# A Perceiver layer on one core: float32r keys and values, experts in two halves, and a new order of work

## The chip, the cores and the metric

The kernel runs on one core of a Trainium2 chip. The metric is the device time of one execution in microseconds (us): the median of three runs of the kernel before is 357.58 us (356.61, 357.58 and 358.7).

## The reference, cut to what matters

Sixteen batches of 64 rows and 256 columns go through three residual sublayers, each behind a layer norm:

```python
x = x + xattn(layernorm(x), ctx)   # differential cross attention to 256 context rows, 8 heads of two halves,
                                   # softmax(q1 k1) - lambda * softmax(q2 k2), per-head normalisation, Wo
x = x + attn(layernorm(x))         # layer 0: causal attention with latent keys/values; layer 1: local attention
                                   # over a window of 64; both with RMS norm, rotary positions, q and k norm
x = x + ffn(layernorm(x))          # per group of 16 rows each of 64 expert slots picks the row with the largest
                                   # logit; relu(row @ f1 + bias) @ f2; added back to the picked row
```

The picks and the softmax are sharp, so the products that lead to them need float32 accuracy, and the kernel keeps it.

## The kernel before, in words

The batches make 8 tiles of 128 rows (two batches each). A tile passes five stages: t0 (norm, queries, keys), t1 (values, cross attention), t2 (cross output, norm, self layer 0), t3 (self layer 1), t4 (norm, logits, choice, selection). `whole_pipeline` runs 12 turns; turn n works on stage t0 of tile n, t1 of tile n-1, ... t4 of tile n-4. In turns 4 to 7 all five stages are in work; turns 8 to 11 drain the pipeline, with one stage less each. Each engine has its own `turn`, a list of steps written out by hand in the order in which that engine does them, with waits on semaphores between them; no planner runs on the chip. After the pipeline all experts are worked on at once (lines 1296 to 1341): f1 for the 64 slots of all groups, bias on VectorE, relu on ScalarE, f2, copies to SBUF, 64 transposes on TensorE, copies again, and 32 products with the stored choice that put the rows back.

Lines that the steps touch: `keys` (L982) and `values` (L990) multiply the context by float32 weights. `max_scores` (L1011) multiplies the rounded parts of queries and keys, VectorE's `largest` (L708) takes the row maxima, `turn_maxima` (L1017) turns them. `scores` (L1028, L1035) adds the maxima and three products of float32r parts (upper with upper, upper with lower, lower with upper). `cross_probs` (L399) is the exponential. `cross_values` (L1050) multiplies the probabilities by values, and by ones for their sums, in two key chunks each. `cross_spread` (L1055) averages the squares, `cross_out` is an L976 product with `xo_w`. `self_scores` (L1077 mask, L1082 products), `self_values` (L1093), `self_out` (L976 with `o_w`) belong to the self layers. `q_masked` (L771) and `queries_masked` (L699) write four masked copies of the queries. `select` (L1119) picks rows with the one-hot matrix `perm_bd`, in upper and lower float32r parts, `selected` (L475) copies them out. Experts: f1 L1304, f2 L1318, copies L952 and L633, transposes L1331, placing L1340, addition L959, store L313. POOL does the rotary sines (L337) and the lower parts of queries and rows (L346, L356).

All loads are on SP's queue, in the order of the listing. Tile n's context waits until `values` of tile n-1 are through; f1 (4 MB) goes out behind tile 1's context, f2 (4 MB) behind tile 2's.

Of the kernel before, what the change touches and what calls it, by code (L numbers as in the profile page):

```python
# [13 lines left out]
P = 128  # L14
# [34 lines left out]
C_EPS = C_GPAR + TG  # L49
# [8 lines left out]
def constants():  # L58
# [13 lines left out]
    c[:, C_GRP:C_GRP + TG] = (p // GT)[:, None] == np.arange(TG)  # L72
    c[:, C_GPAR:C_GPAR + TG] = (p // SLOTS)[:, None] == np.arange(TG) % 2
# [14 lines left out]
STAGES = 5  # L88
ROOM = {
    "probs0": 0, "scores0": 6, "probs1": 1, "scores1": 2, "probs2": 2, "scores2": 0,  # L90
    "probs3": 0, "scores3": 6, "values_of": 5, "sums": 4, "spread": 0, "cross_out": 0,
# [3 lines left out]
    "xf_t": 3, "logits": 1, "perm_t": 5, "sel0": 3, "sel1": 1, "xn_t": 1,  # L95
    "queries": 2, "keys0": 1, "keys1": 5, "values0": 4, "values1": 1, "max0": 6,
    "max1": 6, "max2": 2, "max3": 2, "nm_t": 6,
    "fold": 4,
# [4 lines left out]
def perceiver_layer(nc, x, ctx_t, xq, xk, xv, xo, lam, norms, gq, kvd_t, kv_up, go, lqkv, lo_w,  # L103
                    ctrl, f1, f2, fbias, const, const_h, out):
    with ExitStack() as es:
# [9 lines left out]
        xq_w, xk_w, xv_w, xo_w = (sb(n, [P, DC, D]) for n in ("xq_w", "xk_w", "xv_w", "xo_w"))  # L115
# [17 lines left out]
        inter = f1_room[:, :].rearrange("p (q d) -> p q d", d=D)  # L133
        sel_t = sel_room[:, :].rearrange("p (c s g) -> p c s g", c=DC, s=SLOTS)
        inter_t = sel_room[:, :].rearrange("p (c g s) -> p c g s", c=DC, g=GROUPS)
# [10 lines left out]
        inner = room[:, 0:SP * GROUPS].rearrange("p (q g) -> p q g", g=GROUPS)  # L146
# [16 lines left out]
        ctx_s = sb("ctx_s", [P, DC, RB * SC])  # L163
# [5 lines left out]
        xn = sb("xn", [P, D])  # L169
        xn_t = sb("xn_t", [P, DC, P])  # L170
# [4 lines left out]
        v_x = sb("v_x", [P, RB * SCC, D])  # L175
# [26 lines left out]
        rec = per_layer("rec", [P, SUB])  # L202
        xf = sb("xf", [P, D])
# [5 lines left out]
        perm_bd = sb("perm_bd", [P, TG, SLOTS], F32R)[:, :, :]  # L209
# [14 lines left out]
        def bc(ap, n):  # L224
# [6 lines left out]
          inner_mm bias_done inner_done inter_mm interT_a interT_v tr_mm inter_a inter_v scat_mm y_done  # L231
          s_hT_mm1 s_hT1 h_sq1 h_rs1 s_qkv_mm1 s_raw1 s_rotc1 s_rots1 s_sq1 s_vbd1 s_ss1 s_rn1 s_rot1 s_qk1
          s_qkT_mm1 s_qkT1 s_qbd1 s_sc_mm1 s_probs1 s_pv_mm1 s_o21 s_o2T_mm1 s_o2T1 s_wo_mm1 s_x3 s_mv s_rstd s_xf
          s_xfT_mm s_xfT s_lg_mm s_perm s_permT_mm s_pbd s_permm s_xfhi s_xflo s_sel_mm s_sel s_hT_mm0 s_hT0 h_sq0
          h_rs0 s_qkv_mm0 s_raw0 s_rotc0 s_rots0 s_sq0 s_vbd0 s_ss0 s_rn0 s_rot0 s_qk0 s_qkT_mm0 s_qkT0 s_qbd0
          s_sc_mm0 s_probs0 s_pv_mm0 s_o20 s_o2T_mm0 s_o2T0 s_wo_mm0 h_second c_st_mm c_probs c_pv_mm c_sum_mm
          c_sums c_scaled c_z c_att c_squares c_dz c_var_mm c_xlog c_xrstd c_y c_xo_mm c_x2 c_mv c_rstd h_first k_mv
          k_rstd k_xn k_xnT_mm k_xnT k_q_mm k_qf k_qup k_qhi k_qrest k_qlo k_key_mm k_khi0 k_klo0 k_khi1 k_klo1
          k_val_mm k_vx k_max_mm0 k_nmax k_max_mm1 k_max_mm2 k_max_mm3 k_nmparts k_nmT_mm k_nm""".split()
        S = {n: sem(n) for n in names}  # L240

        def passed(engine, name, tile, of=1, at=1):

            if tile >= 0:
                engine.wait_ge(S[name], of * min(tile, TILES - 1) + at)
# [5 lines left out]
        def whole_pipeline(turn, after=None):  # L251

            for n in range(TILES + STAGES - 1):
                turn(*[n - i if 0 <= n - i < TILES else None for i in range(STAGES)])
                if after and n in after:
                    after[n]()
# [128 lines left out]
        def _(act):  # L385
# [92 lines left out]
            def turn(t0, t1, t2, t3, t4):  # L478
# [49 lines left out]
                if t3 is not None:  # L528
                    h_log(1)
# [863 lines left out]
```

## Time and profile before

| what | value |
|---|---|
| runs | 356.61, 357.58, 358.7 us |
| the profiled execution's own time | 360.46 us |
| its span, first to last instruction | 358.7 us |
| TensorE busy / weight loads / VectorE / ScalarE / POOL | 326.3 / 232.6 / 224.9 / 182.9 / 66.3 us |
| mean granted TensorE clock | 0.957 |

TensorE's busy time includes overlap: matmuls are pipelined, so one that is listed with 0.39 us may be followed by the next 0.23 us after its start. What a group of products costs TensorE is read from the start of its first to the start of what comes next. A granted clock of 1.00 is 2.4 GHz, 0.50 is 1.2 GHz.

### The profile page before, as it was taken

The numbers are of one execution on the slowest core, as the hardware profiler recorded it, in microseconds if no ns is written. First come the engines' busy times: TensorE is split into PE (matmuls) and PEld (weight loads), VectorE is DVE, ScalarE is ACT, GpSimd is POOL, SyncE is SP. The second block draws the span as 40 slices with busy tenths as digits, with TensorE's granted clock in tenths as the row PEclk, the third lists the DMA queues.
The fourth block names the chain that finished last, engine by engine and source line by source line (L and its number), as shares of the span: only waits on it lengthen the run. The fifth ranks groups of instructions, "written<-read, shape, count | busy, mean of one in ns | idle before, by whom it ended". The sixth has DMA issues, their size and how long they took to land.

```text
span 358.7 us, 9231 instructions
## 1 busy us (share of the span) xinstructions
PE 326.3 (91%) x3899; PEld 232.6 (65%) x3908; DVE 224.9 (63%) x542; ACT 182.9 (51%) x450; POOL 66.3 (18%) x108
## 2 busy tenths in 40 slices
PE   0989899999999999999999999999995968679986
PEld 0676675775777577657775777577672544359984
DVE  1855955856676576757685667667656654124776
ACT  2234383576349444844583557346566352214762
POOL 1302111320332122213121312132113020000000
PEclk9999999999999999999999999999999895559999
DMA  7949096010010002000100010000000000000003
GB/s 233 316 135 386 13 308 224 0 60 2 2 61 3 2 0 60 3 2 2 58 5 2 0 60 3 2 0 3 2 2 0 2 0 2 1 2 3 4 0 119
DMA packets 14313, 18.65 MB, mean 52 GB/s; under 512 B 1088, under 2 KB 13888, under 8 KB 14016
## 3 DMA queue, kind: packets, MB, share of 16 engines
q1 hardware_dynamic: 14272, 18.06, 15.3%
q8 instruction: 31, 0.51, 0.6%
q14 instruction: 10, 0.08, 0.1%
HBM read 17.01 MB, written 1.05 MB: 50 GB/s over the span
## 4 chain that ended last, share of the span: by engine, by line
PE 84%; DVE 8%; ACT 4%; DMA 2%; issue 1%; SPq 1%; DVEq 0%
PE bank L976 12%; PE bank L1050 9%; PE bank L982 7%; PE bank L1035 7%; PE bank L990 6%; PE bank L1082 5%; PE bank L970 5%; PE bank L1093 5%; PE bank L1318 4%; PE bank L1119 3%; PE bank L1028 3%; PE bank L1011 3%; PE bank L1304 3%; PE bank L1000 2%; PE bank L1077 2%; PE bank L1331 2%
## 5 line engine op out<-in xcount | busy, mean ns | idle before, releaser
L708 DVE TENSOR_REDUCE nmax<-bank 128x4 f32<-128x1024 f32 x32 | 38.2, 1220 | 13.1 <-PE bank L1011 13.0
L337 POOL TENSOR_TENSOR rot_s<-raw,cst 128x160 f32<-128x160 f32 x32 | 20.9, 674 | 71.8 <-ACT raw L444 71.8
L982 PE MATMUL bank<-ctx_s,xk_w 128*128 128x512 f32 x64 | 31.8, 625 | 0.0
L990 PE MATMUL bank<-xv_w,ctx_s 128*128 128x256 f32 x128 | 30.6, 382 | 1.0 <-DVE qkv_w L670 1.0
L462 ACT ACTIVATE probs<-bank 128x1024 f32<-128x1024 f32 x16 | 16.4, 1025 | 23.3 <-PE bank L1082 23.3
L990 PEld LDWEIGHTS bank<-xv_w,ctx_s 128*128 128x128 f32 x128 | 23.5, 190 | 4.2 <-DVE qkv_w L670 1.1
L976 PE MATMUL bank<-qkv_w,hn_t 128*128 128x384 f32 x64 | 24.5, 506 | 0.9 <-ACT hn_t L429 0.9
L771 DVE TENSOR_SCALAR q_bd<-q_t,cst 128x256 f32<-128x256 f32 x64 | 20.9, 398 | 5.6 <-ACT q_t L456 5.6
L465 ACT COPY hn_t<-bank 128x256 f32<-128x256 f32 x16 | 5.9, 373 | 34.7 <-PE bank L1100 34.7
L1093 PEld LDWEIGHTS bank<-v_bd,probs 128*64 128x64 f32 x512 | 16.9, 143 | 7.1 <-issue 3.8
L1035 PE MATMUL bank<-q_hi,k_hi 64*128 64x256 f32 x128 | 20.6, 319 | 0.0
L346 POOL TENSOR_TENSOR q_lo<-room,cst 128x256 fp32r<-128x256 f32 x32 | 20.5, 670 | 0.2
L982 PEld LDWEIGHTS bank<-ctx_s,xk_w 128*128 128x128 f32 x64 | 11.9, 198 | 12.2 <-issue 10.0
L1082 PE MATMUL bank<-q_bd,room 64*64 64x256 f32 x256 | 19.3, 418 | 0.0
L1093 PE MATMUL bank<-v_bd,probs 128*64 128x34 f32 x512 | 18.6, 230 | 0.8 <-ACT probs L462 0.8
L350 POOL TENSOR_TENSOR room<-room 128x256 f32<-128x256 f32 x8 | 5.8, 727 | 72.0 <-ACT room L408 72.0
L970 PE MATMUL bank<-cst,turn_r 128*128 128x128 f32 x64 | 13.8, 298 | 5.8 <-DVE turn_r L760 5.8
L754 DVE TENSOR_REDUCE qk_ss<-turn_r 128x20 f32<-128x320 f32 x16 | 7.8, 486 | 16.7 <-ACT turn_r L447 16.7
L976 PE MATMUL bank<-o_w,hn_t 128*128 128x256 f32 x64 | 17.7, 406 | 0.5 <-ACT hn_t L465 0.5
L1035 PE MATMUL bank<-q_lo,k_hi 64*128 64x256 f32 x128 | 18.0, 278 | 0.0
L1035 PE MATMUL bank<-q_hi,k_lo 64*128 64x256 f32 x128 | 17.9, 277 | 0.0
L779 DVE RECIPROCAL rec<-bank 128x16 f32<-128x16 f32 x16 | 4.1, 254 | 22.1 <-PE bank L1093 22.1
(143 smaller groups left out, 751.2 us busy)
## 6 DMA issues: line engine op xcount, KB each, us to landing
ctx_s<-in_ctx_t SPq DMA_DIRECT2D x16, 256.0 KB, 2.9
f_room<-in_f SPq DMA_DIRECT2D x1, 4096.0 KB, 15.6
f_w<-in_f SPq DMA_DIRECT2D x1, 4096.0 KB, 16.8
out<-x_all SPq DMA_DIRECT2D x8, 128.0 KB, 1.9
x_all<-in_x SPq DMA_DIRECT2D x1, 896.0 KB, 9.7
csth<-in_const_h SPq DMA_DIRECT2D x1, 672.0 KB, 6.9
sel_room<-in_lqkv SPq DMA_DIRECT2D x1, 384.0 KB, 6.1
xk_w<-in_xk SPq DMA_DIRECT2D x1, 256.0 KB, 2.8
```

The lines of the kernel that those rows point to most:

```text
L337: last = g.tensor_tensor(rot_s[l][:, :, to], src[:, :, fr], sin, ALU.mult)
L346: last = g.tensor_tensor(q_lo[:, :, :, j, :], q_rest, rows, ALU.mult)
L708: v.tensor_reduce(nmax[:, 4 * i:4 * i + 4], two_banks(f"max{i}").rearrange("p v (a s) -> p (v a) s", a=2), AX, ALU.max, negate=True).then_ ...
L771: last = v.tensor_scalar(q_bd[l][:, :, :, j, :], q_t[l][:, :, :, :], cst[:, C_ROW4 + j:C_ROW4 + j + 1], None, ALU.mult)
L970: last = tr(dst[:, c * P:c * P + P], src[:, c * P:c * P + P], ident)
L976: last = mm(dst, lhs_t[:, c, :], w[:, c, :], start=(c == 0), stop=(c == DC - 1))
L982: last = mm(one_bank(f"keys{m}"), xk_w[:, c, m * P:m * P + P], ctx_s[:, c, :], start=(c == 0), stop=(c == DC - 1))
L990: last = mm(one_bank(f"values{b}")[:, s * D:s * D + D], ctx_s[:, c, o:o + P], xv_w[:, c, :], start=(c == 0), stop=(c == DC - 1))
L1035: last = mm(dst[:, hv, s * SC:s * SC + SC], kk[rows, c, k0:k0 + P], qq[rows, c, b, :, :].rearrange("p j t -> p (j t)"), start=False, stop= ...
L1050: last = mm(dst[32 * r:32 * r + 32, o:o + P], w, pr[:, r // 2, p0:p0 + P], start=(s == 0), stop=(s == SCC - 1))
L1082: last = mm(dst[b * T:b * T + T, hv, c * D:c * D + D], k_t[l][rows, c, b * T:b * T + T], q_bd[l][rows, c, b, :, :].rearrange("p j t -> p ( ...
L1093: last = mm(one_bank(f"self_of{l}")[head % 2 * T:head % 2 * T + T, o:o + RB * (HD + 1)], pr[:, g % 2, p0:p0 + T], v_bd[l][:, g, :, :].rear ...
```

## The change

- A float32 product is replaced by three float32r products for keys (all tiles but the first, whose keys stay whole) and values: weights and context are split into an upper part (ScalarE: `key_weights_upper`, `value_weights_upper`, `ctx_upper`) and a lower part (POOL: `..._lower`, `ctx_lower`).
- The sums of probabilities: VectorE adds the two key chunks (`halves_summed`), TensorE then makes four products with ones instead of eight.
- The self mask and the selection are made on halves of the array (64 rows each).
- Masked copies of the queries are written by one VectorE instruction out of PSUM; ScalarE's copy of the turned queries goes, as does its copy of the plain queries. The self values are spread by ScalarE instead of VectorE.
- The experts are worked on in two parts, A (tiles 0 to 3) and B (tiles 4 to 7). Part A is put among the last turns. f2's product is turned around (rows of slots by columns of f2), VectorE's 32x32 transpose replaces TensorE's transposes and copies, and `scatter` places rows with choices that POOL spreads (`choice_spread`).
- Stage t0 now holds all four `max_scores` and the values too. The first two turns and everything from turn 7 on are written out step by step (`first_turns`, `last_turns`); the turns between have a new order. PSUM banks are dealt out anew.
- TensorE multiplies zeros or the mask in places where it waits (50 small products at the start, `kept_warm` near the end).
- Loads: context of tile n goes out when its lower part for tile n-1 is done; the last 20 of f2's 32 rows wait for the last cross values (their room holds weights and context before).

```diff
+        sel_parts = [sel_room[:, i * 4096:(i + 1) * 4096] for i in range(2)]
+        spare = f2_w[:, 12:SP, :].rearrange("p q d -> p (q d)")
+        xk_hi, xk_lo, xv_hi, xv_lo = (sb(n, [P, DC, D], F32R) for n in ("xk_hi", "xk_lo", "xv_hi", "xv_lo"))
+        ctx_hi, ctx_lo = (sb(n, [P, DC, RB * SC], F32R) for n in ("ctx_hi", "ctx_lo"))
...
-                sp.wait_ge(S["k_val_mm"], 2 * (tile - 1) + 2)
+                sp.wait_ge(S["k_ctx_lo"], tile)
...
-                    sp.dma_start(f2_w[:, :, :], f2.rearrange("(q p) d -> p q d", p=P)).then_inc(S["w_f"], 16)
+                    sp.dma_start(f2_w[:, 0:12, :], f2.rearrange("(q p) d -> p q d", p=P)[:, 0:12, :]).then_inc(S["w_f"], 16)
+            sp.wait_ge(S["c_pv_mm"], 32)
+            sp.dma_start(f2_w[:, 12:SP, :], f2.rearrange("(q p) d -> p q d", p=P)[:, 12:SP, :]).then_inc(S["w_f"], 16)
...
+            def ctx_lower():
+                for c in range(DC):
+                    for b in range(RB):
+                        s = slice(b * SC, b * SC + SC)
+                        last = g.tensor_tensor(ctx_lo[:, c, s], ctx_s[:, c, s], ctx_hi[:, c, s].bitcast(F32), ALU.subtract)
+                last.then_inc(S["k_ctx_lo"], 1)
...
+            def ctx_upper():
+                a.copy(ctx_hi[:, :, :], ctx_s).then_inc(S["k_ctx_hi"], 1)
+            def values_spread(l):
+                for b in range(RB):
+                    rows = slice(b * T, b * T + T)
+                    last = a.activation(v_bd[l][rows, :, b, 0:HD], heads(raw[l][rows, QK:QKV]), ACT.Copy, scale=hrs[l][rows, 0:1])
...
+            def halves_summed(i):
+                p = probs[ROOM[f"probs{i}"]]
+                v.tensor_tensor(halves[i % 2], p[:, :, 0:SC], p[:, :, SC:2 * SC], ALU.add).then_inc(S["c_half"], 1)
             def q_masked(l):
-                for j in range(REP):
-                    last = v.tensor_scalar(q_bd[l][:, :, :, j, :], q_t[l][:, :, :, :], cst[:, C_ROW4 + j:C_ROW4 + j + 1], None,
-                                           ALU.mult)
-                last.then_inc(S[f"s_qbd{l}"], 1)
+                shape = [P, DC * RB, REP, T]
+                v.tensor_tensor(q_bd[l][:, :, :, :, :].rearrange("p c b j t -> p (c b) j t"),
+                                one_bank(f"q_t{l}")[:, 0:D].rearrange("p (u t) -> p u t", t=T).unsqueeze(2).broadcast_to(shape),
+                                cst[:, C_ROW4:C_ROW4 + REP].unsqueeze(1).unsqueeze(3).broadcast_to(shape),
+                                ALU.mult).then_inc(S[f"s_qbd{l}"], 1)
+            def slots_to_rows(part, x):
+                to = slot_out[part][:, :, 64 * x:64 * x + 64].rearrange("p m (d e) -> p d m e", e=2)
...
+                v.transpose(to, src).then_inc(S["e_t"], 1)
...
+            def keys(m):
+                for c in range(DC):
+                    for w, s in ((xk_hi, ctx_hi), (xk_lo, ctx_hi), (xk_hi, ctx_lo)):
+                        last = mm(one_bank(f"keys{m}"), w[:, c, m * P:m * P + P], s[:, c, :],
+                                  start=(c == 0 and w is xk_hi and s is ctx_hi), stop=(c == DC - 1 and s is ctx_lo))
             def values(b):
...
-                        last = mm(one_bank(f"values{b}")[:, s * D:s * D + D], ctx_s[:, c, o:o + P], xv_w[:, c, :],
-                                  start=(c == 0), stop=(c == DC - 1))
+                        for x_part, w in ((ctx_hi, xv_hi), (ctx_hi, xv_lo), (ctx_lo, xv_hi)):
+                            last = mm(one_bank(f"values{b}")[:, s * D:s * D + D], x_part[:, c, o:o + P], w[:, c, :],
...
             def cross_values(i, summed):
+                if summed:
+                    for r in range(4):
+                        last = mm(dst[32 * r:32 * r + 32, o:o + P], ones[:, :], halves[i % 2][:, r // 2, r % 2 * P:r % 2 * P + P],
+                                  start=True, stop=True)
...
             def self_scores(l):
-                for hv in range(2):
-                    mm(dst[:, hv, :], ident_h, mask_h, start=True, stop=False, skip_group_check=True)
+                for b in range(RB):
+                    for hv in range(2):
+                        rows = slice(hv * HALF, hv * HALF + HALF)
+                        mm(dst[b * T:b * T + T, hv, :], ident_h[rows, rows], mask_h[rows, :], start=True, stop=False,
+                           skip_group_check=True)
...
+            def select():
+                for c in range(DC):
+                    for part in (xf_hi, xf_lo):
+                        for v in range(2):
+                            rows = slice(v * HALF, v * HALF + HALF)
+                            last = mm(two_banks("sel")[:, v, c * 256:c * 256 + 256], part[rows, c * P:c * P + P],
+                                      perm_bd[rows, :, :].rearrange("p g s -> p (g s)"),
...
+            def expand(part, j):
+                dst = one_bank(f"f1{'AB'[part]}{j}")
+                for r in range(4):
+                    for h in range(2):
+                        for c in range(DC):
+                            for a in range(2):
+                                slot, at = 16 * r + 4 * j + 2 * h + a, 16 * r + 4 * j + 2 * a + h
+                                last = mm(dst[a * FF:a * FF + FF, (2 * r + h) * 32:(2 * r + h) * 32 + 32],
+                                          f1_w[:, c, slot * FF:slot * FF + FF], sel_t[part][:, c, at, :],
+            def contract(part, j):
+                dst = two_banks(f"f2{'AB'[part]}{j}")
+                for h in range(2):
+                    for r in range(4):
+                        for a in range(2):
+                            last = mm(dst[32 * r:32 * r + 32, a, h * D:h * D + D], inner[part][a * FF:a * FF + FF, j, r, h, :],
+                                      f2_w[a * FF:a * FF + FF, 8 * r + 2 * j + h, :], start=True, stop=True)
+            def scatter(n):
+                rows = slot_out[n // 4][:, :, :].rearrange("p m (d e) -> p m e d", e=2)
+                for e in range(2):
+                    for odd in range(2):
+                        for j in range(4):
+                            g = n % 4 * TG + 2 * j + odd
+                            last = mm(one_bank(f"out{n}")[32 * j:32 * j + 32, e * P:e * P + P],
+                                      perm_spread[n][:, 2 * odd + e, 2 * j:2 * j + 2, :].rearrange("p g t -> p (g t)"),
+                                      rows[:, g // 2, g % 2, :], start=(odd == 0), stop=(odd == 1))
...
+                expand(1, 0)
+                expand(1, 1)
+                pe.wait_ge(S["e_re"], 5)
+                pe.wait_ge(S["e_y"], 4)
+                contract(1, 0)
+                expand(1, 2)
+                pe.wait_ge(S["e_re"], 6)
+                contract(1, 1)
+                expand(1, 3)
+                pe.wait_ge(S["e_re"], 7)
+                contract(1, 2)
+                pe.wait_ge(S["e_re"], 8)
+                contract(1, 3)
+                pe.wait_ge(S["e_px"], 8)
+                pe.wait_ge(S["e_t"], 8)
+                scatter(5)
...
```

## Rows read from the trace of the kernel before

**Rows 1.** The page, the chain that ended last: shares of the span by engine

```profile
PE 84%; DVE 8%; ACT 4%; DMA 2%; issue 1%; SPq 1%; DVEq 0%
```

**Rows 2.** Busy time by stretch: stretch, its length, busy us of each engine, granted clock, DMA

```profile
0.00:35.40 35.40, 26.36 (x283) 18.41 (x283) 17.87 (x40) 12.09 (x22) 6.30 (x20) 1.00 0.80 269
...
165.40:200.50 35.10, 34.94 (x409) 24.26 (x409) 24.15 (x63) 19.94 (x54) 8.21 (x12) 1.00 0.05 17
...
265.50:287.70 22.20, 16.84 (x145) 10.64 (x145) 14.41 (x41) 11.81 (x38) 4.39 (x6) 0.92 0.00 1
287.70:305.50 17.80, 12.59 (x81) 8.00 (x81) 8.57 (x23) 7.15 (x21) 2.88 (x4) 0.73 0.00 1
305.50:319.40 13.90, 8.24 (x19) 4.21 (x18) 3.21 (x9) 3.81 (x9) 0.72 (x1) 0.50 0.00 1
319.40:358.70 39.30, 34.63 (x640) 32.63 (x640) 22.81 (x32) 18.54 (x24) 0.00 (x0) 0.95 0.09 29
```

**Rows 3.** The timeline of TensorE in turn 7: start us, us, engine, line

```profile
168.00 1.89 PE L990 MATMUL bank<-xv_w,ctx_s 128*128 128x256 f32 x8
169.72 0.38 PE L970 MATMUL bank<-cst,h 128*128 128x128 f32 x2
...
182.56 0.28 PE L1035 MATMUL bank<-q_lo,k_hi 64*128 64x256 f32 x2
182.68 0.29 PE L1035 MATMUL bank<-q_hi,k_lo 64*128 64x256 f32 x2
...
183.25 0.65 PE L1050 MATMUL bank<-probs,ones 128*32 128x128 f32 x16
183.82 0.44 PE L970 MATMUL bank<-cst,turn_r 128*128 128x128 f32 x2
...
190.60 0.61 PE L1077 MATMUL bank<-csth 128*128 128x512 bf16 x2
191.13 1.11 PE L1082 MATMUL bank<-q_bd,room 64*64 64x256 f32 x16
...
196.46 0.50 PE L1119 MATMUL bank<-perm_bd,xf_hi 128*128 128x512 f32 x1
196.79 0.39 PE L1119 MATMUL bank<-perm_bd,xf_lo 128*128 128x512 f32 x1
197.02 1.88 PE L982 MATMUL bank<-ctx_s,xk_w 128*128 128x512 f32 x4
198.74 0.38 PE L1100 MATMUL bank<-cst,q_t 128*128 128x128 f32 x2
```

**Rows 4.** The start: the first tile's keys on TensorE

```profile
10.57 4.68 PE L982 MATMUL bank<-ctx_s,xk_w 128*128 128x512 f32 x8
```

**Rows 5.** Groups by line, with mean ns; durations by line (min/median/max ns)

```profile
L708 DVE TENSOR_REDUCE nmax<-bank 128x4 f32<-128x1024 f32 x32 | 38.2, 1220 | 13.1 <-PE bank L1011 13.0
L704 DVE TENSOR_TENSOR k_lo<-bank,k_hi 128x512 fp32r<-128x512 f32 x16 | 11.0, 685 | 1.2 <-ACT k_hi L423 1.2
L952 DVE COPY sel_room<-bank 128x512 f32<-128x512 f32 x8 | 10.5, 1310 | 4.8 <-PE bank L1318 4.8
...
L699 DVE TENSOR_SCALAR q_hi<-room,cst x32: 345/350/819, 11.6 to 219.9; 128x256 fp32r<-128x256 f32 x32
L337 POOL TENSOR_TENSOR rot_s<-raw,cst x32: 515/526/1017, 49.6 to 293.7; 128x160 f32<-128x160 f32 x32
```

**Rows 6.** The timeline at the end: the last tile's cross output, experts, store

```profile
268.31 1.13 PE L976 MATMUL bank<-xo_w,att 128*128 128x256 f32 x4 [0.53 <-DVE att L735]
...
319.47 9.43 PE L1304 MATMUL bank<-sel_room,f_room 128*64 128x64 f32 x256 [0.72 <-issue]
...
328.83 14.51 PE L1318 MATMUL bank<-room,f_w 64*128 64x64 f32 x256
...
351.92 3.66 PE L1340 MATMUL bank<-f_room,perm_m 128*32 128x256 f32 x64
...
352.63 3.45 DVE L959 TENSOR_TENSOR x_all<-bank,x_all 128x256 f32<-128x256 f32 x8 [0.34 <-PE bank L1340]
```

More of the change, by code:

```diff
@@ L235, in perceiver_layer @@
[L235 to L239, printed above, removed]
+          xk_parts
@@ L240, in perceiver_layer, with passed, whole_pipeline @@
         S = {n: sem(n) for n in names}
-        def passed(engine, name, tile, of=1, at=1):
-            if tile >= 0:
-                engine.wait_ge(S[name], of * min(tile, TILES - 1) + at)
+        def passed(engine, name, count):
+            if count > 0:
+                engine.wait_ge(S[name], count)
         block = es.enter_context(nc.Block())
         PARTS = [(b, c) for b in range(RB) for c in range(DC)]
-        def whole_pipeline(turn, after=None):
-            for n in range(TILES + STAGES - 1):
+        def whole_pipeline(first_turns, turn, last_turns):
+            first_turns()
+            for n in range(FIRST, LAST):
@@ L358, in turn @@
             def turn(t0, t1, t2, t3, t4):
+                if t0 is not None:
+                    pool.wait_ge(S["k_ctx_hi"], t0 + 1)
+                    ctx_lower()
                 if t3 is not None:
+                    x_and_h(t3)
                     pool.wait_ge(S["s_raw1"], t3 + 1)
@@ L807, in choice_kept @@
[L807 to L816 removed]
+                shape = [P, TG // 2, 4, 16]
@@ L864, in turn @@
                     qk_sums(1)
+                if t1 is not None:
+                    dve.wait_ge(S["c_probs3"], t1 + 1)
+                    dve.wait_ge(S["c_sum_mm"], 4 * t1 + 2)
+                    halves_summed(3)
+                if t3 is not None:
                     dve.wait_ge(S["s_rots1"], t3 + 1)
@@ L965, in _, with kept_warm @@
             tr = nc.tensor.transpose
+            def kept_warm(room, n):
+                for _ in range(n):
+                    mm(one_bank(room), ident_h, mask_h, start=True, stop=True)
             def turned(dst, src):
@@ new lines, in select @@
+            def select():
+                for c in range(DC):
+                    for part in (xf_hi, xf_lo):
[3 more added lines that the diff above has]
+                                      perm_bd[rows, :, :].rearrange("p g s -> p (g s)"),
+                                      start=(part is xf_hi), stop=(part is xf_lo))
+                last.then_inc(S["s_sel_mm"], 1)
@@ L1334, in _ @@
[L1334 to L1342 removed]
+                    pe.wait_ge(S["c_xrstd"], 2 * t0 - 1)
@@ L1345 @@
+                    values(0)
+            pe.wait_ge(S["presets"], 8)
+            for _ in range(50):
+                mm(one_bank("xn_t")[:, 0:P], nm_parts[:, :], nm_parts[:, :], start=True, stop=True)
+            pe.wait_ge(S["w_cst"], 16)
+            whole_pipeline(first_turns, turn, last_turns)
 _LAYOUT = ["x", "ctx_t", "xq", "xk", "xv", "xo", "lam", "norms", "gq", "kvd_t", "kv_up", "go", "lqkv", "lo_w",
```

1888 lines of the change are left out of this document (1453 added, 435 removed), and 12 rows, old and new, of the table ROOM.

## The prediction

> **What bounds the kernel now.** I read the chain that ended last first: TensorE holds 84% of it [rows 1], so the question of every stretch is what keeps TensorE waiting. The busy time by stretch answers it [rows 2]. The reader is to see three kernels in one: in a full turn (165.4 to 200.5 us) TensorE is busy for 34.94 of 35.10 us, VectorE for 24.15, ScalarE for 19.94 and POOL for 8.21, so there the sum of the products is the time; in the first 35.4 us TensorE idles for 9.0 us, with loads and the first tile's chain ahead of it; in the last three turns (265.5 to 319.4) it idles for 5.4, 5.2 and 5.7 us and is granted 0.92, 0.73 and 0.50, because one tile's chain goes through all engines; and behind them come the experts, 39.3 us. Then I read TensorE's timeline in turn 7, start to start, for the price of each group [rows 3], the start [rows 4], VectorE's prices [rows 5] and the end [rows 6].
>
> **The sum** is made against the profiled execution: span 358.7 us, its own time 360.46, and the median of the runs 357.58, 0.8% lower. I carry the difference over to the median. Two runs of this kernel can't tell less than 0.5% from no change.
>
> **Products that become cheaper** [rows 3]. Keys: one half costs 1.72 us (197.02 to 198.74). A whole-array float32r product of 512 columns takes 0.23 (196.79 to 197.02); six make 1.38, a gain of 0.34, fourteen times: 4.8. Values: 1.72 (168.00 to 169.72) for one batch. Two float32r products of 256 columns on half the rows, each with its own weights, run side by side in 0.12 (182.56 to 182.68); I take 0.12 for a whole-array one, so twelve are 1.44, a gain of 0.28, sixteen times: 4.5. Sums: sixteen records in 0.57 (183.25 to 183.82) become eight, 0.29; 32 times 0.28: 9.0. Mask: 0.53 (190.60 to 191.13) for two; four quarter-array ones side by side, 0.27 if they overlap as the quarter products behind them do, 0.53 if not; I take 0.26, and 13 of the 16 lie ahead of the last tile's cross output: 3.4. Selection: 0.56 for each half of the columns (196.46 to 197.02), 1.12 in all; four pairs at 0.12 and the 0.10 that the first one costs more: 0.6. Gain 0.5, four times ahead of that point: 2.0. Sum 23.7; in a full turn 3.4 of 35.1.
>
> **Who takes the work, and its cover.** VectorE adds four `halves_summed` a tile, 128x512, nearest L704 with 0.685 [rows 5]: 2.7 us a turn; the masked copies in one instruction, the self values to ScalarE and the smaller one-hot matrix give back 2.1. So 24.8 of about 32. ScalarE, by estimate from pieces of like size: the upper context 1.0, the self values 1.0, less the copies of turned queries 0.75: 21.2. POOL: four `ctx_lower` of 0.8 (L337: 0.53 for 160 columns [rows 5]), less one subtraction: 10.5. All have room, but sums now wait for VectorE behind ScalarE, and the queues are in order; I put 0.35 us of new waits into each of six turns: 2.1. Nothing is charged for: `choice_spread` on POOL (idle at the end [rows 2]); the 50 zero products (about 5 us ahead of the queries, which wait for their weights anyhow; without that cover 1 to 2 us); context loads, which go out earlier; and the late rows of f2, 2.5 MB behind the last cross values, wanted some 20 us later.
>
> VectorE's additions read both inputs from SBUF, as does `ctx_lower`, and the trace shows what such meetings with POOL cost: L699 takes 0.35 us and up to 0.82, L337 0.53 and up to 1.02 [rows 5]. The Trainium skill (SBUF — State Buffer, Who interferes with whom) says that a VectorE instruction with two SBUF inputs and a POOL one that reads SBUF share a port pair, and that the second is held until the first ends. By that rule, which the two rows bear out in size, every addition could be held once.
>
> **The front** gives something back. The first keys start at 10.57 [rows 4], two wholes end at 14.3, four maxima of 1.22 [rows 5] at about 20.5, and the scores start at 22. VectorE then has, ahead of the first cross output, four additions, the second tile's four maxima (4.9) and some 8 us of small pieces, foldings of weights among them: 15.5 us from 25.5, when the first probabilities are there. So turn 2 starts at 42. Before, turn 1 ended at 35.4, and 3.7 us of values and maxima of tile 1 have been moved in front of that line: 39.1. The front is 2.9 later although 3.0 us of the gains above fall in it: 5.9 to be taken off. From below it is 0, if VectorE's pieces fit into its waits.
>
> **The last turns.** Part A's `expand` is put in front: its 128 products are as many as all of f1 has now, with half the columns. The experts' stretch has 32.63 us of weight loads in 34.63 [rows 2], so I count loads: 256 records in 9.43 [rows 6] give 2.35 for one `expand`; by columns alone it would be 1.2. I take 2.2, so 8.8 for part A. So the point that was the last cross output at 268.31 [rows 6] comes at 268.3 - 23.7 + 8.8 + 5.9 + 2.1 = 261.4. From there to the first expert product took 51.2 (to 319.47). Taken off: 2.5 for the clock in the last stretch (8.24 us of TensorE at 0.50 [rows 2], partly on the chain), 1.5 in the one before, 1.2 for the queries' copy and the selection, if `kept_warm` holds the clock; and 2.5 because `cross_out` now stands ahead of the older tiles' self values and outputs and its norm runs beside them. Contracting and scattering of part A, 7 us, go into the idle 16. So 43.5.
>
> **Experts, part B.** Four `expand` 8.8; four `contract`: L1340 has 64 records of 256 columns in four strips in 3.66 [rows 6], so 32 records with both row halves at work take 0.9, without that 1.8; three stand between the expands, and the last one waits for bias and relu: ends at 12.7. Then four transposes of 128x1024 out of PSUM, for which no row exists: from below L708, 1.22 for as many elements; from above twice L952, 2.62, a copy that writes single elements far apart [rows 5]. I take 1.4, near L708, since the new writes go in pairs: 5.6. Four `scatter` at 0.9, one addition (3.45/8 [rows 6]), and 2.6 from the last addition's end at 356.1 to 358.7: 25.0 in place of 39.2.
>
> The skill (SBUF — State Buffer, Door 1: The DMA port swizzle) says that two accesses in one 16-byte line go at full pace and that stepping on to another line each time costs. By it the pairs would be as cheap as L708, 0.7 us less on the sum; the trace agrees on the costly side, L952.
>
> **Sum:** 261.4 + 43.5 + 25.0 = 329.9, that is 28.8 less, and 357.6 - 28.8 gives **329 us**.
>
> **The rivals.** (A) VectorE and POOL set the turn: every addition is held by a `ctx_lower` piece (0.8 each, 3.2 a turn), the sums come late, the next maxima with them, and the turn stays near 35. For it: VectorE at 24.8 + 3.2 of 32 in a strict order, with TensorE behind it twice a turn. Against: in turns of 35.1 its 11 us of slack never stopped TensorE [rows 2]. Price: 3.05 in four full turns and about 1.5 in two: +15, 344 us. (B) The order by hand is better than I read it: no front loss, no new waits, 2.5 more off the chain: 318 us. (C) Slower: float32r products with whole 128-row operands run at float32's pace, two columns' time each, so that the split buys nothing (the change then doesn't do what it says). A product of 512 columns would take 0.43, a quarter of 1.72; the keys 12 x 0.43, 2.4 us a tile more than I count, the values as much: 36 us, 365. It decides once a 512-column product takes over 0.40. Against it stands L1119's 0.23 in this trace [rows 3]. (D) The transposes cost far more than any copy: at 2.62 they give 334, within my range; the gain is gone at about 5 us each if the four of part A hold up the chain as well. Nothing in the rows speaks for that.
>
> **How the numbers follow.** Forecast 0.69, A 0.15, B 0.10, C 0.03, D beyond its bound 0.03. The range holds forecast, A and most of B: from 315 (B with cheap transposes and an `expand` of 1.9) to 346 (A with transposes at 2.62); `contract` without overlap (+3.6) and `expand` at 2.35 lie inside. Faster by over 0.5%: the forecast, A and B, 0.94; slower: C and most of D, 0.05; the same 0.01.
>
> **What would show it.** Right: full turns of about 32 us with TensorE busy over 31; L990's products 0.12 apart, the keys' 0.23; sums half as long; TensorE idle at the end of the front with VectorE as releaser; a granted clock near 1.00 up to the last selection; four transposes in a row of 1.2 to 1.6 us and some 25 us from the first part-B expert product to the end. Wrong: a turn of 35 with waits for `halves` or maxima (A); L990's products 0.2 apart (C); transposes of several us (D); or a drain in which part A's work stands in front of the last tile's own steps, so that the 43.5 grow again towards 51.

## The result, and the profile after

The changed kernel takes 310.28 us (median of 4 runs, 310.03 to 310.73) against 357.1 for the kernel before beside it (354.97 to 358.7): a ratio of 0.869, 95% interval 0.865 to 0.874. The profiled execution has a span of 308.3 us at a mean granted clock of 0.989. The prediction said 329.0 with a range from 315 to 346. The sign was right and the size was not: the change brought 47 us, not 29.

The page of the changed kernel, the chain that ended last: TensorE still holds nearly all of it, as in [rows 1].

```profile
PE 80%; DVE 8%; ACT 8%; DMA 2%; issue 1%; SPq 1%; DVEq 0%
```

The busy time by stretch of the changed kernel (columns as in [rows 2]), cut where TensorE begins a turn, and at the steps that the prediction's sum was cut at:

```profile
0.00:39.64 39.64, 33.85 (x354) 27.40 (x354) 26.12 (x50) 16.98 (x30) 14.84 (x33) 0.96 0.87 299
...
153.26:183.53 30.27, 30.07 (x398) 24.44 (x398) 25.23 (x54) 20.88 (x54) 9.66 (x15) 1.00 0.06 19
...
213.07:242.51 29.44, 29.44 (x589) 24.66 (x588) 18.20 (x44) 19.12 (x52) 5.33 (x9) 1.00 0.29 91
242.51:283.68 41.17, 37.82 (x543) 24.84 (x541) 32.34 (x65) 25.01 (x73) 15.04 (x25) 1.00 0.04 12
283.68:308.30 24.62, 17.08 (x512) 14.48 (x512) 8.38 (x13) 1.67 (x4) 1.66 (x3) 0.93 0.09 29
```

The reader is to see that a full turn takes 30.27 us where it took 35.06 (the stretch of 35.10 in [rows 2] is cut a little wider), with TensorE busy for all but 0.2 of it both times. So nothing was won or lost in waits there: the products themselves take 4.8 us less in each full turn, and the prediction had 3.4. At 242.51 TensorE is through with the turn of the last tile's cross output. In the kernel before that point was the cross output itself, at 268.31 [rows 6], and the prediction put it at 261.4; in the changed kernel the cross output comes sooner, at 235.10, with older tiles' self values and outputs and one `expand` behind it. I compare at 242.51, where about the same work is done. From there to the first expert product of part B it is 41.2 us (43.5 predicted), and from that to the end 24.6 (25.0). Of the 21.6 us by which the span is shorter than the predicted 329.9, 2.4 lie in the front (39.6 for 42), 16.5 in the turns, 2.3 and 0.4 behind them; how the 16.5 and the 2.3 divide depends on where that point is taken.

TensorE's timeline in a full turn of the changed kernel (start us, us, engine, line), to be read from start to start:

```profile
132.63 0.43 PE L1884 MATMUL bank<-f_w,ones 128*32 128x128 f32 x8
132.87 0.62 PE L1892 MATMUL bank<-room,f_w 128*32 128x128 f32 x16
133.31 0.40 PE L1884 MATMUL bank<-f_w,ones 128*32 128x128 f32 x8
133.52 0.62 PE L1892 MATMUL bank<-probs,f_w 128*32 128x128 f32 x16
...
135.74 0.40 PE L1816 MATMUL bank<-ctx_hi,xk_lo 128*128 128x512 f32 x1
135.97 0.40 PE L1816 MATMUL bank<-ctx_lo,xk_hi 128*128 128x512 f32 x1
...
137.79 1.04 PE L1796 MATMUL bank<-cst,turn_r 128*128 128x128 f32 x8
138.58 0.48 PE L1816 MATMUL bank<-ctx_hi,xk_hi 128*128 128x512 f32 x1
...
140.15 0.41 PE L1921 MATMUL bank<-csth 64*64 64x512 bf16 x4
140.39 1.09 PE L1927 MATMUL bank<-q_bd,room 64*64 64x256 f32 x16
...
145.09 0.28 PE L1826 MATMUL bank<-xv_hi,ctx_lo 128*128 128x256 f32 x1
145.21 0.28 PE L1826 MATMUL bank<-xv_hi,ctx_hi 128*128 128x256 f32 x1
```

The prices that the prediction took for the new products hold: keys 0.23 apart, values 0.12. But look at what the change leaves as it was. Sixteen records of cross values take 0.44 (132.87 to 133.31), where sixteen records of the same shape took 0.57 in [rows 3]; eight transposes of queries and keys take 0.79 (137.79 to 138.58), where two took 0.37 (183.82 [rows 3] to 184.19) three times a turn, and 0.28 once. The kernel before again, with the end of those two transposes and with sixteen records whose next group has their own shape:

```profile
181.14 0.64 PE L1050 MATMUL bank<-room,v_x 128*32 128x128 f32 x16
181.60 0.62 PE L1050 MATMUL bank<-room,ones 128*32 128x128 f32 x16
...
184.19 0.32 PE L1050 MATMUL bank<-probs,v_x 128*32 128x128 f32 x4
```

Added up over a full turn, the changed products gain 2.9 us (keys 0.59, values 0.31, sums 1.19, mask 0.38, selection 0.45; 3.4 predicted), the maxima's products, which now wait a little, take 0.25 more (1.53 and 1.78), and so those that the change does not touch gain about 2.1. That gain had no term in the sum. What these groups have that is new is their neighbours.

### The profile page after: what moved, and what is told of

Its sections match the earlier page's. It is cut to its first block, busy times and chain, and to the rows that moved or that the text cites. A ratio compares the mean times of both kernels' runs of the same rounds, so it can differ in the third digit from the quotient of the medians.

```text
span 308.3 us, 9814 instructions
## 1 busy us (share of the span) xinstructions
PE 289.7 (94%) x4263; PEld 229.8 (75%) x4263; DVE 227.1 (74%) x458; ACT 182.2 (59%) x464; POOL 92.5 (30%) x152
## 4 chain that ended last, share of the span: by engine, by line
PE 80%; DVE 8%; ACT 8%; DMA 2%; issue 1%; SPq 1%; DVEq 0%
PE bank L1802 14%; PE bank L1826 8%; PE bank L1871 8%; PE bank L1816 6%; PE bank L1980 5%; PE bank L1938 5%; PE bank L1892 5%; PE bank L1796 4%; PE bank L1864 3%; PE bank L1847 3%; PE bank L1884 3%; ACT v_bd L577 2%; PE bank L2002 2%; PE bank L1836 2%; DMA f_w<-in_xq 2%; PE bank L1967 2%
## 5 line engine op out<-in xcount | busy, mean ns | idle before, releaser
L373 POOL TENSOR_TENSOR ctx_lo<-f_w,ctx_hi 128x256 fp32r<-128x256 f32 x32 | 22.5, 733 | 29.2 <-ACT ctx_hi L539 29.2
L1160 DVE TENSOR_TENSOR f_w<-probs 128x512 f32<-128x512 f32 x24 | 18.5, 773 | 11.3 <-PE bank L1884 7.1
L515 ACT ACTIVATE probs<-bank 128x1024 f32<-128x1024 f32 x24 | 24.4, 1020 | 2.5 <-PE bank L1871 1.8
L1826 PE MATMUL bank<-xv_hi,ctx_hi 128*128 128x256 f32 x64 | 20.6, 323 | 1.0 <-ACT room L527 0.5
L1230 DVE TENSOR_TENSOR q_bd<-bank,cst 128x1024 f32<-128x1024 f32 x16 | 19.1, 1220 | 2.7 <-PE bank L1796 2.7
L1826 PE MATMUL bank<-xv_lo,ctx_hi 128*128 128x256 f32 x64 | 18.8, 294 | 0.0
L1826 PE MATMUL bank<-xv_hi,ctx_lo 128*128 128x256 f32 x64 | 18.7, 292 | 0.0
L1980 PEld LDWEIGHTS bank<-sel_room,f_room 128*64 128x64 f32 x512 | 15.5, 138 | 2.0 <-issue 1.6
L545 ACT COPY f_w<-bank 128x512 f32<-128x512 f32 x16 | 9.3, 582 | 12.5 <-PE bank L1826 12.5
L1980 PE MATMUL bank<-sel_room,f_room 128*64 128x32 f32 x512 | 16.3, 223 | 0.1
```

The costliest lines, as they stand in the source:

```text
L373: last = g.tensor_tensor(ctx_lo[:, c, s], ctx_s[:, c, s], ctx_hi[:, c, s].bitcast(F32), ALU.subtract)
L515: a.activation(probs[ROOM[f"probs{i}"]][:, :, :], two_banks(f"scores{i}"), ACT.Exp, scale=HD ** -0.5).then_inc(S[f"c_probs{i}"], 1)
L1160: v.tensor_tensor(halves[i % 2], p[:, :, 0:SC], p[:, :, SC:2 * SC], ALU.add).then_inc(S["c_half"], 1)
L1230: v.tensor_tensor(q_bd[l][:, :, :, :, :].rearrange("p c b j t -> p (c b) j t"), one_bank(f"q_t{l}")[:, 0:D].rearrange("p (u t) -> p u t", ...
L1826: last = mm(one_bank(f"values{b}")[:, s * D:s * D + D], x_part[:, c, o:o + P], w[:, c, :], start=(c == 0 and x_part is ctx_hi and w is xv_ ...
L1980: last = mm(dst[a * FF:a * FF + FF, (2 * r + h) * 32:(2 * r + h) * 32 + 32], f1_w[:, c, slot * FF:slot * FF + FF], sel_t[part][:, c, at, : ...
```

## The experiments

**Is it the order?** The kernel before, regrouped, and the changed kernel, mixed.

```
# kernel before: TensorE, every turn
-cv(1,sum) q1 cv(1) q0 xf cv(2,sum) k1 cv(2) k0 cv(3,sum) logits cv(3)
+cv(1,sum) q1 q0 k1 xf k0 cv(1) cv(2,sum) cv(2) cv(3,sum) cv(3) logits
-    "k_t0": 2
+    "k_t0": 7
```

> The kernel before, with the order of some TensorE instructions altered in every turn: the transposes of queries and keys and of the final rows stand in one block ahead of the cross values, which then follow each other, with the logits behind them; the bank of k_t0 is another. No product is added, dropped or changed. The theory of neighbours expects seven changes of kind fewer per full turn and the transposes at their side-by-side price: 0.6 to 1.0 us per turn over about seven turns, so a ratio of 0.985 (0.979 to 0.989) to the kernel before. The rival of fixed prices expects 1.000 within 0.004, or above it where a moved wait bites.

Measured: 354.3 us, ratio 0.985 (0.980 to 0.989); a full turn 33.95 us in place of 35.06. The timeline of that kernel shows where (start us, us, engine, line):

```profile
147.02 0.87 PE L970 MATMUL bank<-cst,turn_r 128*128 128x128 f32 x6
147.73 0.38 PE L970 MATMUL bank<-cst,xf 128*128 128x128 f32 x2
...
148.26 0.64 PE L1050 MATMUL bank<-probs,v_x 128*32 128x128 f32 x16
148.72 0.62 PE L1050 MATMUL bank<-probs,ones 128*32 128x128 f32 x16
149.16 0.62 PE L1050 MATMUL bank<-probs,v_x 128*32 128x128 f32 x16
```

The cross values are now 0.44 apart, as in the changed kernel, and not one product is other than before (one of them writes to another bank). So order alone is worth 1.1 us per full turn.

```
# changed kernel: TensorE, middle turns
-q1 k1 q0 k0 (8 transposes), keys(1) (6 products)
+one transpose, one product of keys(1), one transpose, ...
```

> The changed kernel, with nothing but the order of some TensorE instructions altered: in the five middle turns the eight transposes of the queries and keys of the two self layers, which stand side by side, alternate one by one with the six products of keys(1), which follow them. Same instructions, same operands, same number. The theory of neighbours (a product pays some 0.085 us more where the one ahead of it has another kind of operand or another array shape) sees about 46 more such changes in the five turns and so expects about +3.9 us: 314.2, within 313.4 to 315.5, with the group of transposes and keys some 0.8 us longer per full turn. The rival (each product has its own price, and the changed kernel gained because its products wait less) expects no change: 310.3 within 0.6.

Measured: 314.27 us, turns of 31.29 in place of 30.27. The number is the expected one, but the timeline refuses the reason:

```profile
139.45 0.27 PE L2395 MATMUL bank<-cst,turn_r 128*128 128x128 f32 x1
139.48 0.48 PE L2386 MATMUL bank<-ctx_hi,xk_hi 128*128 128x512 f32 x1
139.79 0.27 PE L2395 MATMUL bank<-cst,turn_r 128*128 128x128 f32 x1
...
140.49 0.38 PE L2395 MATMUL bank<-cst,turn_r 128*128 128x128 f32 x2
142.09 0.41 PE L1921 MATMUL bank<-csth 64*64 64x512 bf16 x4 [1.23 <-ACT room L580]
```

A transpose and a product of the keys take 0.34 together (139.45 to 139.79), just what they take side by side with their like (0.10 and 0.23). The turn is longer because the last transposes come later, so that the self scores wait 1.23 us for ScalarE's copy, which the products of keys(1) had covered. This run is no evidence for a price of neighbours.

**Which neighbours pay?** Two meters behind the last product of the changed kernel: blocks of one kind, blocks of another, then both in alternation. The first:

> The changed kernel with a meter behind its last product: for seven pairs of kinds of product (all of 256 moving columns; float32, float32r and bf16 on the whole array, float32 and float32r on half the rows, float32 with 32 weight columns), twelve of one kind, twelve of the other, then twelve of each in alternation. The theory of neighbours expects the 24 in alternation to take longer than the 24 in two blocks, by 22 times 0.085 us = 1.9 us for float32 with float32r, and by something like 1 to 2 us where only the array shape changes; it leaves open which kinds pay. The rival of fixed prices expects the two stretches of each pair to be equally long within 0.1 us.

It showed no price between float32, float32r and bf16 on the whole array (under 0.02 us a change), and 0.2 us at each change between whole and half rows. In its second half the granted clock fell, so the second one has bf16 products between the pairs:

> A second meter behind the last product of the changed kernel, with bf16 products between the pairs so that the clock stays up; eight of one kind, eight of the other, then eight of each in alternation. The first meter showed no price between float32 and float32r on the whole array (12 pairs in alternation as long as in blocks) and 0.20 us at each change between whole and half rows. The refined theory, that a change of array shape or between a transpose and a product pays and a change of operand type does not, expects for the 16 in alternation against the 16 in blocks: float32 with float32r +0.0 to 0.2 us; transposes with float32r and with float32 +1.2 to 1.8 (0.10 a change, as in the run that mixed transposes and keys); float32 with 64 columns, float32 with 32 columns and float32r with half rows +2.2 to 3.0 (0.16 to 0.20 a change). The first theory (every change of kind 0.085) expects +1.2 in every pair.

The busy time by stretch of that kernel: for each pair first the two blocks, then the alternation, in the order of the expectation (with transposes and float32 as the third pair).

```profile
310.69:315.11 4.42, 4.42 (x27) 4.01 (x26) 0.00 (x0) 0.00 (x0) 0.00 (x0) 1.00 0.00 0
315.11:319.51 4.40, 4.40 (x27) 3.86 (x25) 0.00 (x0) 0.00 (x0) 0.00 (x0) 1.00 0.00 0
323.88:325.72 1.84, 1.84 (x19) 1.84 (x18) 0.00 (x0) 0.00 (x0) 0.00 (x0) 1.00 0.04 9
325.72:327.57 1.85, 1.85 (x18) 1.81 (x17) 0.00 (x0) 0.00 (x0) 0.00 (x0) 1.00 0.00 0
331.95:336.28 4.33, 4.33 (x27) 3.87 (x26) 0.00 (x0) 0.00 (x0) 0.00 (x0) 1.00 0.00 0
336.28:340.62 4.34, 4.34 (x25) 3.50 (x24) 0.00 (x0) 0.00 (x0) 0.00 (x0) 1.00 0.00 0
344.99:352.14 7.15, 7.15 (x35) 4.97 (x33) 0.00 (x0) 0.00 (x0) 0.00 (x0) 1.00 0.00 0
352.14:361.78 9.64, 9.64 (x33) 3.91 (x33) 0.00 (x0) 0.00 (x0) 0.00 (x0) 1.00 0.00 0
366.16:373.28 7.12, 7.12 (x35) 4.53 (x33) 0.00 (x0) 0.00 (x0) 0.00 (x0) 1.00 0.00 0
373.28:382.71 9.43, 9.43 (x34) 3.48 (x33) 0.00 (x0) 0.00 (x0) 0.00 (x0) 1.00 0.00 0
387.00:389.27 2.27, 2.27 (x19) 2.00 (x16) 0.00 (x0) 0.00 (x0) 0.00 (x0) 1.00 0.00 0
389.27:394.09 4.82, 4.82 (x17) 2.89 (x16) 0.00 (x0) 0.00 (x0) 0.00 (x0) 1.00 0.00 0
```

Operand type and transposition cost nothing (4.42 and 4.40, 1.84 and 1.85, 4.33 and 4.34). A change of array shape costs: the alternation has fourteen more of them (the last pair, cut behind its last product, thirteen) and takes 2.49, 2.31 and 2.55 us more, that is 0.18, 0.17 and 0.20 each, whether columns (64, 32) or rows (64) change. All products of the meter write to one PSUM bank, so it is no change of bank that costs. Both meters are one execution each. My first theory was wrong in its form (any change of kind), and the part of the refined one that had transposes pay was wrong too.

The Trainium skill says so (TensorEngine Tiling (Array Packing), Key Properties): a change of the tiling mode, and not just of the tile, drains TensorE. The trace agrees in what pays and what doesn't, with 0.17 to 0.20 us as the price; that a drain is what takes the time no run here shows apart.

Counted in the timelines, neighbours of different array shape are 33 in a full turn of the kernel before, 25 in the regrouped one and 15 in the changed one. The eight fewer of the regrouped kernel gained 1.11 us, 0.14 each, somewhat less than in the meter. At 0.14 to 0.20 the 18 fewer of the changed kernel make 2.5 to 3.6 us, by estimate. What has to be explained is 2.1 in the groups that were not touched, and parts of the gains of sums and mask, which have other neighbours too: some 2.5, at the lower end.

**Does the price hold inside the changed kernel?**

```
# changed kernel: TensorE, middle turns
-self_values(1)  (16 products, 128*64); values(1) (12 products, 128*128)
+4 of self_values(1), 3 of values(1), 4, 3, 4, 3, 4, 3
```

> The changed kernel with the same products in another order at one place of the middle turns: the 16 products of layer 1's self values (64 weight columns) and the 12 of one batch of values (whole array, float32r), which stand one after the other, alternate four against three. That makes six more changes of array shape in each of four full turns. The refined theory (0.16 to 0.20 us at each change of shape) expects +1.0 to 1.2 per full turn, 31.3 to 31.5 us, and +3.8 to 4.8 in all. The rival of fixed prices expects turns of 30.3.

```profile
147.32 0.43 PE L2382 MATMUL bank<-v_bd,room 128*64 128x34 f32 x8 [0.50 <-ACT probs L583]
147.68 0.39 PE L2389 MATMUL bank<-xv_hi,ctx_hi 128*128 128x256 f32 x1
147.90 0.28 PE L2389 MATMUL bank<-xv_lo,ctx_hi 128*128 128x256 f32 x1
148.02 0.28 PE L2389 MATMUL bank<-xv_hi,ctx_lo 128*128 128x256 f32 x1
148.23 0.43 PE L2382 MATMUL bank<-v_bd,room 128*64 128x34 f32 x8
```

The mixed stretch takes 3.54 us (147.32 to 150.86), its two groups 2.59 in the changed kernel: 0.95 for six changes, 0.16 each, at the lower edge of what was expected. The turn grows by more than expected, to 32.18, and the time to 318.75, because the second group's wait now stands ahead of the first one too (0.50 us for ScalarE's probabilities), and one turn fell to the lower clock (the last section).

**Rivals for the cheap groups.** A wait on something long done, ahead of each of 30 pieces of a turn:

> The changed kernel with a wait for the constants' load, long fulfilled, put ahead of each of the 30 pieces of TensorE's middle turns. It asks whether the groups that the change left as they were became cheaper because there are other waits between them. The theory of neighbours expects nothing: the time of the changed kernel within 0.7 us, turns of 30.3. The rival, that a fulfilled wait costs issue time, expects 0.03 to 0.05 us each, 0.9 to 1.5 per full turn: 4 to 7 us more.

310.69 us, turns of 30.34: fulfilled waits cost nothing that matters, so their number is not the cause. The changed kernel on the same chip:

> The changed kernel once more, on the chip of the three runs beside it, as their measure: 310.3 within 1.0, and full turns of 30.27 us.

309.89 us, ratio 0.865 (0.861 to 0.870), turns of 30.27.

**The terms of the sum, undone one at a time.**

```
# x_keys                                          # x_sums
-for w, s in (hi,hi), (lo,hi), (hi,lo): mm(...)   -for r in range(4): mm(... halves ...)
+mm(keys, xk_w, ctx_s)                            +for r in (0, 1, 2, 3, 0, 1, 2, 3): mm(... halves ...)
# x_mask
-four products of a quarter of the array each
+two products of the whole array, 512 columns
```

> The changed kernel with the float32r keys undone: tiles 1 to 7 take their keys with two whole float32 products each, as the first tile does, and SyncE reloads the context only behind them; the splitting work of ScalarE and GpSimd stays. By the prices of the rows (3.63 us per tile whole, 3.04 split) +0.59 for each of seven tiles: +4.1, 314.4 (313.4 to 315.4). The theory of neighbours takes back some of it, since whole products stand among float32 neighbours: +2 to +3. If the keys were hidden behind another engine: 310.3 within 0.6.

> The changed kernel with each of the four products of a sum issued twice (the same value is written twice), so that TensorE has the eight products per part of the kernel before, while VectorE's additions stay. If TensorE's products bound every turn, eight tiles lengthen by what the sums are shorter now (2.28 against 1.09 us per full turn): +8.7, 319 (317.5 to 320). If VectorE, which has the additions, or another engine carried part of the turn, less: +0 to +5.

> The changed kernel with the mask of each self layer written by two whole-array products of 512 columns, as before, in place of four quarter-array ones. By the rows (0.84 us for both layers in a full turn before, 0.46 now) 0.38 per full turn, 3.0 us in all: 313 (312 to 314). A theory that has these products hidden behind the wait for VectorE's masked queries, which ends last there, expects under 1 us.

Keys: 314.06 us, turns of 30.91, so 0.65 per full turn; the term of 0.68 was right. Sums: 316.23, under the 317.5 to 320 expected, with turns of 31.04: four products more per part cost 0.77 per turn, not the 1.19 by which the sums became cheaper; the other 0.4 came with their neighbours. Mask: 312.73, turns of 30.46: 0.19 for an expected 0.38. The timeline has the mask 0.61 longer (1.07 for 0.46, with two changes of shape more) and the scores behind it 0.12, but the maxima's products behind those take 1.34 in place of 1.78: they wait less. The theory that a wait ends last there is half right.

**Does VectorE carry the turn (rival A)?**

```
+if i % 2 == 0: maximum over probs[i] into a tile that nobody reads
 halves[i % 2] = probs[i] first half + second half
```

> The changed kernel with more work for VectorE: ahead of two of the four additions of a tile stands a maximum over the same 128x1024 probabilities into a tile that nobody reads, some 1.2 us each, so VectorE has 27.6 us of work in a full turn of 30.3 and hands over two of the halves later. If TensorE's products set the turn, as the changed profile says, VectorE's idle 5 us take it up: full turns at most 0.5 longer, 310 to 313. If VectorE's queue sets the turn (rival A of the prediction), the turns grow by 2.4 and the time by 15 to 18 us.

316.62 us, turns of 30.97: 0.7 longer for two maxima of 1.21 each. Neither theory expected that, it lies between them: VectorE doesn't set the turn (2.4 longer then), but its slack isn't free either. The groups that grew are the cross values and a projection ahead of them, where the sums wait for VectorE.

**The start and the end.**

```
-for _ in range(50): zero products at the start   # x_nozeros
-kept_warm(...)  21 products in the last turns    # x_nowarm
```

> The changed kernel without its 50 products of zeros at the start. If they are what lets the first queries and keys run at the full clock, these go back to what the kernel before shows (first queries 1.84 in place of 0.99 us, first keys 4.6 in place of 3.5), the front gets 1.9 us longer and the time is 312.2 (311 to 313.5). If the first tile's chain waits for loads and other engines anyhow, it is that of the changed kernel within 0.7 us.

> The changed kernel without the 21 bf16 products that only keep TensorE busy in the last tiles' stretch. If they hold the clock there, the stretch goes back to the 0.7 and 0.5 of the kernel before and costs 2.5 to 4 us more: 314 (312 to 315). If the last tiles' chain is one of other engines, so that TensorE's clock matters little, the time stays within 0.7 us.

Without zeros 311.2 us, 1.3 more than beside it: the first queries take 1.87 and the first keys 4.28 us (1.00 and 3.53 with the zeros), the keys near the 4.68 of [rows 4]. The rows grant the clock at 1.00 there with and without zeros, so why the zeros shorten them stays open. Without the warming products 311.85, 1.6 to 2.0 more than the two medians of the changed kernel and just under the 312 to 315 expected. The stretch of 21 us with the last tiles' chain, with them (the changed kernel again) and without:

```profile
262.00:283.00 21.00, 18.97 (x257) 12.16 (x258) 13.54 (x28) 10.47 (x30) 12.03 (x20) 1.00 0.06 20
```

```profile
262.00:283.00 21.00, 15.81 (x199) 10.72 (x197) 12.95 (x27) 8.94 (x26) 10.57 (x17) 0.84 0.03 9
```

**Is there a better order?** Two tries, both slower.

```
# j_more: score rows of three parts, then their products; values(1) ahead of both
#         self values, which follow each other; select behind self_out(0)
# j_cv:   cross values and sum 0 right behind the scores; qkv1 behind them, in another bank
```

> The changed kernel with more like products side by side in the middle turns of TensorE: the maxima rows of three scores ahead of their products, the values right behind the maxima's products, the selection next to the second batch of values, the self values of both layers in a row. The theory of neighbours counts six changes of operand kind fewer per full turn, 0.085 us each: 0.5 per full turn, 2.3 us in all (1.3 to 3.3 less than the changed kernel beside it). The rival of fixed prices expects no gain, or a loss where a moved step makes another engine wait.

> The changed kernel with one change of shape fewer per middle turn and a wait less: the cross values and sums of the first part follow the scores at once, ahead of layer 0's turned input, layer 1's projection goes behind them into the bank of the cross output, and ScalarE takes the last probabilities and the turned input ahead of layer 1's projection. The refined theory expects 0.16 us per full turn for the change of shape and up to 0.2 for the sum that now waits for the addition: turns of 29.9 to 30.1 in place of 30.27 and 1 to 2 us in all, unless layer 1's chain, 1 us later, meets its own waits; then no gain, or a loss of up to 0.5 per turn.

The first gave 316.19 us and turns of 31.67. It was drawn up while I still took operand types for the price: it has 19 changes of type for 27, but 15 of shape as before, and so nothing to win; two steps that stand behind moved ones then wait for ScalarE, 0.41 and 0.46 us in a turn, of the 1.4 that it grew by. The second has 14 changes of shape, and gave 312.12 us and turns of 30.54. Its cross values stand in a bank that the third score is still read from:

```profile
159.62 0.65 PE L1896 MATMUL bank<-probs,f_w 128*32 128x128 f32 x16 [0.47 <-ACT probs L515]
```

It saved 0.16 and paid 0.47 at that place. The changed kernel stays the fastest of all that were run.

## Why the prediction was wrong, step by step

- **What bounds the kernel: right.** TensorE's products set every full turn, before and after.
- **Products that become cheaper: the failed step.** It summed 23.7 us from the groups whose products change, and charged the order of the rest at nothing. It named the order only as a source of new waits (2.1) and in rival B, where it would save waits. But the price of a group depends on the shape of its neighbour, and the new order has 18 changes of shape fewer per full turn: some 2.5 us, most of it in groups that the change does not touch. The trace of before had the sign of it: [rows 3] prices sixteen records at 0.57 where the next group has another shape, and in the same turn sixteen with a group of their own shape behind them took 0.46 (181.14 to 181.60). Against the 3.4 less 0.35 of waits, a full turn gained 4.8, that is 1.7 more, or 5 of the 16.5 us in turns 4 to 6. The four `expand` of part A are 0.8 of them, and 1.7 come from the term of the front (below). The other 9 lie in the turns ahead of these and behind them; between the first cross output and the point compared at, the kernel before has 210 changes of shape and the changed one 100, but what they cost in those turns was not taken apart.
- **Sizes of the terms.** Keys 0.59 in the timeline and 0.65 undone for 0.68, values 0.31 for 0.56 (the first of twelve costs 0.22), sums 0.77 on their own for 1.12, mask 0.38 for 0.52 (not free of its neighbours), selection 0.45 for 0.5. So without the order the gain summed here would have been too large, not too small.
- **New waits: near.** 0.35 per turn predicted, 0.25 at the maxima's products.
- **The front: mis-sized.** 42 predicted, 39.6 measured. The term was 1.7 too large besides: it set 42 against 39.1 for the kernel before, whose first cross output starts later:

```profile
40.83 1.13 PE L976 MATMUL bank<-xo_w,att 128*128 128x256 f32 x4
```

  VectorE's 15 us of pieces fit; TensorE waits for it and for ScalarE only in halves of a microsecond. In this execution the clock was granted at 0.62 and 0.53 from 16 to 20 us, where the first values run; the same front took 38.2 in `x_mixed`, with 1.00 there.
- **From the point of the last cross output to part B: 41.2 for 43.5.** The clock stayed up as predicted, and the run without the warming products shows that they are why.
- **Part B: 24.6 for 25.0.** `expand` 1.99 for 2.2, `contract` 1.02 for 0.9, and the transposes 1.16 each for 1.4: the near bound, L708, was the right one. `scatter` took 0.92 at the full clock for the 0.9, but the first two 1.68 and 1.35: TensorE had waited 4.89 us for the transposes, and from 300.6 to 303.0 the granted clock is 0.50. In the changed kernel's timeline:

```profile
283.68 3.92 PE L1980 MATMUL bank<-sel_room,f_room 128*64 128x32 f32 x128
...
300.60 5.06 PE L2002 MATMUL bank<-sel_room,q_bd 128*32 128x128 f32 x128 [4.89 <-DVE sel_room L1268]
```

```profile
295.80 4.64 DVE L1268 STREAM_TRANSPOSE sel_room<-bank 128x1024 f32<-128x1024 f32 x4 [1.70 <-PE bank L1991]
```

- **The rivals.** A is refused: turns of 30.27, and `x_adds` prices VectorE's share. In the rule that stood with it, a VectorE addition with two SBUF inputs and a POOL instruction that reads SBUF hold each other up (the Trainium skill, SBUF — State Buffer, Who interferes with whom). The trace bears it out, but for few additions: six of the 32 took 1.06 to 1.24 us in place of 0.69, and each of the six began while a POOL instruction was under way, in a full turn one of four, behind the sines (`rot_s`):

```profile
L1160 DVE TENSOR_TENSOR f_w<-probs x24: 674/691/1237, 24.9 to 224.3; 128x512 f32<-128x512 f32 x24
```

```profile
130.49 1.00 POOL L359 TENSOR_TENSOR rot_s<-raw,cst 128x160 f32<-128x160 f32 x2 [2.69 <-ACT raw L563]
130.97 1.06 DVE L1160 TENSOR_TENSOR f_w<-probs 128x512 f32<-128x512 f32 x1 [1.17 <-PE bank L1884]
```

  C is refused by 0.23 and 0.12, D by 1.16. B had the right direction with the wrong mechanism: it counted waits, and its 318 still lacked the shapes.

## What to carry to other kernels

Where TensorE is the bound, price a group of products with its neighbours: take its duration from a place where its neighbour has the shape that it will have. Count the changes of array shape in a turn before and after; here each cost 0.14 to 0.20 us, and changes of operand type under 0.02. And when an experiment gives the expected number, look in the timeline whether it gives it at the expected place: `x_mixed` did not.

## What was not expected of the hardware

- A change of array shape between neighbouring products cost 0.17 to 0.20 us in `meter2`, 0.16 in `x_shape` and 0.14 in `b_joined`, at the full clock; a change between float32, float32r, bf16 or a transpose on the whole array cost under 0.02.
- A float32 product of 256 columns stands as two records and takes 0.43 us, a float32r one 0.12, on the whole array.
- The granted clock fell to its lower level while TensorE was busy. In `x_shape` one turn took 36.3 us in place of 32.18, with these rows in its middle:

```profile
180.00:185.00 5.00, 5.00 (x39) 4.04 (x39) 1.24 (x3) 0.34 (x1) 0.00 (x0) 0.60 0.01 3
185.00:190.00 5.00, 5.00 (x46) 4.12 (x45) 3.61 (x7) 1.03 (x3) 3.56 (x6) 0.50 0.00 0
```

In the 5 us ahead of them TensorE was busy for 4.30, with the two waits for ScalarE that it has in every turn. In `meter` the clock fell without any wait: from 340 to 360 us TensorE was busy for 20.00 of 20.00 at 1.00, from 360 to 380 as busy at 0.73, and then 0.50. What made it fall, and in `x_shape` in one turn and not in the others of the same work, stays open.
